# Twelve of 32 pieces of FFN weight rounding moved into the projections, and the attention's projection products placed apart

### What does this kernel compute?

```python
def xattn(x, cond):                       # x is layer-normed, (2048, 512)
    q = (x @ Wq + bq) / sqrt(32); k, v = split(cond @ Wkv + bkv)
    q = fq_sym(q, axis=head_dim); k = fq_sym(k, axis=head_dim)   # round(x / s) * s, s = max|x| / 127
    v = fq_sym(v, axis=tokens)
    attn = softmax(q @ k.T); attn = fq_unsigned(attn)            # s = max / 255
    return (attn @ v) @ Wp + bp
def ffn(x):                               # _qdot rounds both operands to e4m3, gives bf16
    hidden = gelu(_qdot(x, w_gating[0])) * _qdot(x, w_gating[1])
    return _qdot(hidden, w_linear)
x = x + xattn(layernorm(x), ctx)
out = x + ffn(layernorm(x))
```

### Which lines change?

The weights' 32 pieces are split. Pieces 0 to 8 are rounded beside the key tiles, at most one in a key tile, into a work area that lies in the unused part of `qint`; pieces 9 to 11 are rounded behind the quantisation of V, in the first two rows of `Wkv`; the block ends when all are stored. The attention block rounds the other 20: one in each query tile, at the place of the first of the two before, and a second one in query tiles 1, 5, 9 and 13. The key quantisation writes its quotient as int8 and leaves out the separate rounding, and `k_low` of the tile before stands behind the last key operation instead of ahead of the quotient. In the attention the second probability product moves from heads 12 and 13 to heads 11 and 12 (and its `scaled` with it), and the four projection products stand at heads 13, 14, 14 and 15 instead of two at 14 and two at 15; the residual's product stays with the last.

```diff
@@ projections
+    W_EARLY = 9
+    def piece_at(n):
+        return n - n // QUAD if n % QUAD != QUAD - 1 and n - n // QUAD < W_EARLY else None
+        k8 = v8
...
+        def w_in(m):
+            if m < W_EARLY:
+                return w_lent[:, m % 2 * W_COLS:(m % 2 + 1) * W_COLS]
+            return Wkv[:, m % 2, 0:W_COLS]
@@ gpsimd
+                def round_weights(m):
+                    pool.wait_ge(s_wabs, m + 1)
+                    nc.gpsimd.tensor_scalar(w_sig[:, :], w_sig[:, :], E4M3_LEAST, None, ALU.max).then_inc(s_wsig, 1)
+                    pool.wait_ge(s_wsig, m + 1)
+                    nc.gpsimd.tensor_tensor(w_in(m), w_in(m), w_sig[:, :], ALU.add).then_inc(s_wsum, 1)
+                    pool.wait_ge(s_wsum, m + 1)
+                    wait(pool, s_wout, m * 32)
+                    nc.gpsimd.tensor_tensor(w_out[:, :], w_in(m), w_sig[:, :], ALU.subtract).then_inc(s_wr, 1)
                 for n in range(NT):
...
+                    if piece_at(n) is not None:
+                        round_weights(piece_at(n))
...
                 for n in range(NT):
                     nc.gpsimd.tensor_tensor(Vf[:, n, :], Vf[:, n, :], row[:, :], ALU.mult).then_inc(s_vdiv, 1)
+                for m in range(W_EARLY, W_PIECES_FIRST):
+                    round_weights(m)
@@ scalar
+                def magnitudes(m):
+                    if m > 0 and m != W_EARLY:
+                        store_piece(m - 1)
+                    if m + 1 < W_PIECES_FIRST and m + 1 != W_EARLY:
+                        load_piece(m + 1)
+                    act.wait_ge(s_win[m % 2], 32 * (m // 2 + 1))
+                    nc.scalar.activation(w_sig[:, :], w_in(m), ACT.Abs, scale=E4M3_SHIFT).then_inc(s_wabs, 1)
...
                     nc.scalar.copy(krep[:, p, :, 0, :], kf[:, p, :, :]).then_inc(s_khi, 1)
+                    if piece_at(n) is not None and n > 0:
+                        magnitudes(piece_at(n))
...
                     nc.scalar.copy(vint[:, n, :], v8[:, n % 2, :]).then_inc(s_vint, 1)
+                for m in range(W_EARLY, W_PIECES_FIRST):
+                    magnitudes(m)
+                store_piece(W_PIECES_FIRST - 1)
                 act.wait_ge(s_q03T, 2)
                 act.wait_ge(s_vint, NT)
+                act.wait_ge(s_wout, 32 * W_PIECES_FIRST)
@@ vector, keys(n)
-                    if n > 0:
-                        k_low(n - 1)
                     dve.wait_ge(s_krecip, n + 1)
-                    nc.vector.tensor_tensor(k, k, krecip[:, :].unsqueeze(2).broadcast_to([P, H, HD]), ALU.mult).then_inc(s_kdiv, 1)
+                    nc.vector.tensor_tensor(k8[:, p, :].rearrange("p (h d) -> p h d", h=H), k, krecip[:, :].unsqueeze(2).broadcast_to([P, H, HD]), ALU.mult).then_inc(s_kdiv, 1)
...
-                    nc.vector.tensor_scalar(flat(kf, p), flat(kf, p), ROUND, -ROUND, ALU.add, ALU.add).then_inc(s_kround, 1)
-                    dve.wait_ge(s_kround, n + 1)
-                    nc.vector.tensor_tensor(k, k, kscale[:, :].unsqueeze(2).broadcast_to([P, H, HD]), ALU.mult).then_inc(s_kval, 1)
+                    nc.vector.tensor_tensor(k, k8[:, p, :].rearrange("p (h d) -> p h d", h=H),
+                                            kscale[:, :].unsqueeze(2).broadcast_to([P, H, HD]), ALU.mult).then_inc(s_kval, 1)
+                    if n > 0:
+                        k_low(n - 1)
@@ attention, gpsimd
-                    round_weights(2 * t)
+                    round_weights(piece_at(t))
                     split(NG * t + 1)
...
                     split(NG * t + 2)
-                    round_weights(2 * t + 1)
+                    if t in W_TWICE:
+                        round_weights(piece_at(t) + 1)
                     split(NG * t + 3)
@@ attention, tensor
-                    if t < NT and h in (12, 13):
-                        if h == 12 and t + 1 < NT:
+                    if t < NT and h in (11, 12):
+                        if h == 11 and t + 1 < NT:
                             pe.wait_ge(s_q3T, 2 * t + 3)
...
-                        pv(NG * t + 1, h - 12)
-                    if t > 0 and h in (14, 15):
-                        if h == 14 and t < NT:
+                        pv(NG * t + 1, h - 11)
+                    if t > 0 and h == 13:
+                        if t < NT:
                             pe.wait_ge(s_attn, NG * t + 2)
-                        project(t - 1, 2 * h - 28)
-                        project(t - 1, 2 * h - 27)
+                        project(t - 1, 0)
+                    if t > 0 and h == 14:
+                        project(t - 1, 1)
+                        project(t - 1, 2)
+                    if t > 0 and h == 15:
+                        project(t - 1, 3)
@@ attention, scalar
                     if t < NT and h == 7:
-                        weight_magnitudes(2 * t)
+                        weight_magnitudes(piece_at(t))
...
-                    if t < NT and h == 13:
+                    if t < NT and h == 12:
                         scaled(t, 1)
-                    if t < NT and h == 15:
-                        weight_magnitudes(2 * t + 1)
+                    if t in W_TWICE and h == 15:
+                        weight_magnitudes(piece_at(t) + 1)
```

More of the change, by code:

```diff
@@ L74, in carry, with gating_pieces, linear_pieces, projections @@
     eng.sem_inc(passed, 1)
-def projections(nc, x2, xT_d, cT_d, A_Wq, A_bq, A_Wkv, A_bkv, keep):
+W_PIECES = 2 * NT
+W_PIECES_FIRST = 12
+W_TWICE = (1, 5, 9, 13)
+WG_COLS = 2 * D * F // P // W_PIECES
+WL_COLS = F * D // P // W_PIECES
+W_COLS = WG_COLS + WL_COLS
+def gating_pieces(a):
+    return a.rearrange("a (b r) f -> (a b) (r f)", b=P // 2).rearrange("p (n c) -> n p c", c=WG_COLS)
+def linear_pieces(a):
+    return a.rearrange("(p r) f -> p (r f)", p=P).rearrange("p (n c) -> n p c", c=WL_COLS)
+def projections(nc, x2, xT_d, cT_d, A_Wq, A_bq, A_Wkv, A_bkv, A_wg, A_wl, wg_d, wl_d, keep):
     k3T, vint, vscale, vout, q_d, qlast, stats, ident, identb, qrep, q3T = keep
@@ L112, in projections @@
         v8 = sb("v8", [P, 2, D], I8)
+        k8 = v8
+        w_sig = sb("w_sig_first", [P, W_COLS], FP32)
+        w_out = sb("w_out_first", [P, W_COLS], BF16)
+        w_lent = qint[:, 3:NT - 1, :].rearrange("p n d -> p (n d)").bitcast(FP32)
+        wg_from, wl_from, wg_to, wl_to = gating_pieces(A_wg), linear_pieces(A_wl), gating_pieces(wg_d), linear_pieces(wl_d)
+        def w_in(m):
+            if m < W_EARLY:
+                return w_lent[:, m % 2 * W_COLS:(m % 2 + 1) * W_COLS]
+            return Wkv[:, m % 2, 0:W_COLS]
         vdiag = kf[:, 0, :, :].rearrange("p h d -> p (h d)").rearrange("p (c t) -> p c t", c=DC)
@@ L131, in projections @@
         s_kf, s_kmax, s_kscale, s_krecip = sem("k_biased"), sem("k_max"), sem("k_scale"), sem("k_recip")
-        s_kdiv, s_kround, s_kval = sem("k_divided"), sem("k_rounded"), sem("k_value")
+        s_kdiv, s_kval = sem("k_as_int8"), sem("k_value")
         s_khi, s_krest, s_kmid, s_klo = sem("k_hi"), sem("k_rest"), sem("k_mid"), sem("k_lo")
@@ L146, in projections @@
         s_v8, s_q0T, s_q03T = sem("v_as_int8"), sem("first_q_transposed_in_psum"), sem("first_q_transposed")
+        s_win = [sem(f"w_first_loaded{i}") for i in range(2)]
+        s_wabs, s_wsig, s_wsum, s_wr, s_wout = (sem("w_first_abs"), sem("w_first_sigma"), sem("w_first_summed"),
+                                                sem("w_first_rounded"), sem("w_first_stored"))
         s_stat, s_qrep0 = sem("q_stats"), sem("first_q_repeated")
@@ L245, in _, with load_piece, store_piece @@
                 act.dma_start(bq[:, :], A_bq.partition_broadcast(P)).then_inc(s_bqin, 16)
+                def load_piece(m):
+                    act.dma_start(w_in(m)[:, 0:WG_COLS], wg_from[m, :, :]).then_inc(s_win[m % 2], 16)
+                    act.dma_start(w_in(m)[:, WG_COLS:W_COLS], wl_from[m, :, :]).then_inc(s_win[m % 2], 16)
+                def store_piece(m):
+                    act.wait_ge(s_wr, m + 1)
+                    act.dma_start(wg_to[m, :, :], w_out[:, 0:WG_COLS]).then_inc(s_wout, 16)
+                    act.dma_start(wl_to[m, :, :], w_out[:, WG_COLS:W_COLS]).then_inc(s_wout, 16)
+                def magnitudes(m):
[5 more added lines that the diff above has]
+                    nc.scalar.activation(w_sig[:, :], w_in(m), ACT.Abs, scale=E4M3_SHIFT).then_inc(s_wabs, 1)
+                load_piece(0)
                 for n in range(NT):
@@ L251, in _ @@
                     nc.scalar.copy(krep[:, p, :, 0, :], kf[:, p, :, :]).then_inc(s_khi, 1)
+                    if piece_at(n) is not None and n > 0:
+                        magnitudes(piece_at(n))
                     act.wait_ge(s_krest, n + 1)
                     nc.scalar.copy(krep[:, p, :, 1, :], kf[:, p, :, :]).then_inc(s_kmid, 1)
+                    if n == 0:
+                        magnitudes(0)
                     if n == QUAD - 1:
@@ L258, in _ @@
                 nc.scalar.activation(std[:, :], mv[:, :, 1], ACT.Sqrt).then_inc(s_std, 1)
```

(36 more changed lines are left out.)

### Where does the old version spend its time?

How to read it: one execution, slowest core, us unless ns; L and a number is a source line. 1 busy time by engine, 2 the same in 40 slices (tenths; PEclk the granted TensorE clock), 3 DMA queues, 4 the chain that set the end, 5 groups by cost and what they waited for, 6 DMA issues and landing times. The chain is left out here.

```text
span 1141.5 us, 20522 instructions
## 1 busy us (share of the span) xinstructions
PE 909.7 (80%) x7267; PEld 402.7 (35%) x7284; DVE 963.8 (84%) x1608; ACT 863.3 (76%) x1273; POOL 592.7 (52%) x447
## 2 busy tenths in 40 slices
PE   7999997778788777778786787786878634999996
PEld 3444342233333333333333333333333222444442
DVE  4798897999999999999999999998999746676775
ACT  1111154999999998998999998998999705888886
POOL 1121170667877877877678778677786630000000
PEclk9999997677777777886887977867767877999998
DMA  8566523899999989999999999999999959000101
GB/s 266 124 155 155 123 73 92 144 178 179 182 170 194 185 163 199 173 183 185 182 184 182 186 185 183 162 197 154 189 175 167 182 171 334 35 3 36 38 31 44
DMA packets 471013, 175.15 MB, mean 153 GB/s; under 512 B 438656, under 2 KB 449408, under 8 KB 470912
## 3 DMA queue, kind: packets, MB, share of 16 engines
q1 hardware_dynamic: 461968, 148.94, 68.2%
q0 software_dynamic: 7936, 23.08, 6.7%
q10 hardware_dynamic: 1008, 1.84, 0.5%
HBM read 49.15 MB, written 15.60 MB: 57 GB/s over the span
## 5 line engine op out<-in xcount | busy, mean ns | idle before, releaser
L912 ACT ACTIVATE prob<-staged_scores,bias 128x2048 uint8<-128x2048 f32 (+1 forms) x256 | 513.0, 2004 | 50.0 <-DMA wordsT<-prob 29.2
L815 DVE CUSTOM_DVE_ANT_0 staged_scores<-scores_most,zero,stats 128x1536 f32<-128x1536 f32 x256 | 462.6, 1807 | 8.6 <-PE scores_most L726 8.2
L726 PE MATMUL scores_most<-k3T,q3T 96*128 96x512 bf16 x768 | 280.0, 486 | 4.7 <-ACTq L937 4.7
L641 POOL CAST probT<-wordsT 128x2048 uint16<-128x2048 uint8 x128 | 240.5, 1896 | 72.2 <-DMA wordsT<-prob 70.9
L815 DVE CUSTOM_DVE_ANT_0 staged_scores<-scores_last,zero,least 128x512 f32<-128x512 f32 x256 | 207.2, 809 | 45.8 <-PE scores_last L726 14.4
L726 PE MATMUL scores_last<-k3T,q3T 96*128 96x512 bf16 x256 | 123.7, 483 | 111.4 <-DVE floor L815 110.7
L680 PE MATMUL misc<-probT,vint 128*32 128x128 f16 x4096 | 108.9, 269 | 66.6 <-POOL probT L641 41.0
L680 PEld LDWEIGHTS misc<-probT,vint 128*32 128x32 f16 x4096 | 82.1, 120 | 145.2 <-issue 126.8
L726 PEld LDWEIGHTS scores_most<-k3T,q3T 96*128 96x128 bf16 x768 | 88.9, 116 | 110.2 <-issue 69.8
L622 POOL TENSOR_SCALAR w_sig<-w_sig 128x768 f32<-128x768 f32 x32 | 67.9, 2123 | 95.6 <-ACT w_sig L875 95.6
L726 PEld LDWEIGHTS scores_last<-k3T,q3T 96*128 96x128 bf16 x256 | 25.6, 100 | 185.1 <-DVE floor L815 164.9
(11 more groups left out here) (115 smaller groups left out, 1246.8 us busy)
## 6 DMA issues: line engine op xcount, KB each, us to landing
w_in<-in_L_ffn_w_gating_dram POOLq DMA_DIRECT2D x32, 256.0 KB, 3.1
x_in<-in_x_dram SPq DMA_DIRECT2D x16, 256.0 KB, 2.8
cols<-in_x_columns_dram SPq DMA_DIRECT2D x4, 1024.0 KB, 5.8
xres<-in_x_dram SPq DMA_DIRECT2D x16, 256.0 KB, 3.4
w_in<-in_L_ffn_w_linear_dram POOLq DMA_DIRECT2D x32, 128.0 KB, 3.2
wg_scratch<-w_out POOLq DMA_DIRECT2D x32, 128.0 KB, 2.2
x_scratch<-x POOLq DMA_DIRECT2D x16, 256.0 KB, 3.2
x1c<-x_scratch SPq DMA_DIRECT2D x4, 1024.0 KB, 10.5
```

The source lines that it names most:

```text
L641: nc.gpsimd.tensor_copy(halves_out[:, G % GROUPS_KEPT, j, :, :, :], word_bytes[:, i % 2, :, :, :]).then_inc(s_split, 1)
L726: nc.tensor.matmul(out, q3T[0:PARTS * HD, h, :], k3T[0:PARTS * HD, h, u * BANK:(u + 1) * BANK], start=True, stop=True).then_inc(s_scores, 1)
L815: return nc.vector.tensor_tensor_reduce(staged[:, T % STAGES, u * BANK:(u + n) * BANK], scores, zero[:, :].broadcast_to([P, n * BANK]), st ...
L912: nc.scalar.activation(out, src, ACT.Exp, bias=bias[:, T % 2:T % 2 + 1], scale=-1.0, accum_out=sums[:, t % 2, h:h + 1]).then_inc(s_exp, 1)
```

### What were the times without the change?

| | |
|---|---|
| median of 3 runs | 1141.48 us (1140.75 to 1145.92) |
| the profiled execution, own time | 1143.58 us |
| its span in the trace | 1141.5 us |
| granted TensorE clock, mean | 0.837 |
| busy: TensorE, VectorE, ScalarE, GpSimd | 909.7, 963.8, 863.3, 592.7 us |
| projections, attention, FFN (start of each, rounded) | 0, 188, 943 us |

### What was expected?

VectorE was taken to pace the attention stage, TensorE to be busy throughout the key phase. Terms: 1141.5 + 10 + 12.5 + 1 - 1.5 = 1163.5 us; predicted 1163 us, range 1146 to 1177.

### What happened to the run time?

The edit cost 3.7% of the run time.

The changed kernel takes 1186.26 us (median of 4 runs, 1184.55 to 1186.59) against 1143.70 us before (1140.75 to 1146.32). The ratio is 1.037, with an interval of 1.0336 to 1.0404: slower by 42.6 us. The profiled execution took 1186.19 us, its span is 1184.4 us.

A forecast was written before the change was run, and what follows sets the result against it.

The forecast's parts named there:

- The attention: Attention stage: second probability product at head 11 stalls VectorE some 2 us per query tile; net +10 to +18, taken +10 us.
- That bound of 15 us: Attention stage: VectorE paces it, so less rounding on GpSimd and ScalarE can give back about 15 us and no more.
- spreading the projection: Attention, each query tile: projection over three places removes VectorE's wait of 0.79 us, about 10 us in all.
- The pieces behind V: End of projections: three serial pieces of 7 us each from 176.4, then a store; block ends at 200 to 201, +12.5 us.
- The key phase: Key tiles: TensorE busy throughout, VectorE nearly so; nine roundings may slow VectorE, which loses a 0.43 us rounding per tile: +1 us.
- The end: End of the attention stage: one magnitude and a rounding leave, -1.5 us.
- strongest way to a kernel that isn't slower: Attention: GpSimd's cast comes in time for head 11, VectorE keeps 15 us; 1138 to 1140 us; faster 0.06, within 0.5% 0.14.

### Why was the prediction right in its direction and too low in its time?

The main cause of the 42.6 us: the weight pieces were put where they delay VectorE or a barrier, and the second probability product was put ahead of the cast it needs. In the trace the attention block begins 28.4 us later, 17.0 us of it for the three pieces behind V and 11.4 us for the nine beside the keys, and its VectorE stretch (from the first lowering of scores to the last floor) is 13.6 us longer.

**The attention: right in mechanism, near in size.** The prediction said that TensorE's wait for GpSimd's cast (1.52 us at head 12) would grow to about 4 us one head earlier, since the cast stands behind a rounding that ScalarE's magnitude at head 7 starts, and that VectorE would stall some 2 us in each query tile; net of the gains it took +10 us, the low end of its +10 to +18 (32 less 15 is 17, not 18). In one query tile the trace shows a wait of 2.90 us and stalls of 1.63 and 0.46 us; in all it is +13.6 us net. Swapping the cast and the rounding on GpSimd alone takes the stretch from 733.2 to 700.8 us and the kernel from 1186.3 to 1149.0 us. With all products back in their old places (heads 12 and 13, 14 and 15) and the new split of the weights the stretch is 706.2 us, against 719.6 us before the change, and the kernel takes 1157.4 us. So +13.6 is 27.0 us lost by the places, less 13.4 us won by 12 fewer pieces, near the prediction's 25 to 32 us gross and about 15 us to be had. That bound of 15 us was too low all the same: with the cast first the stretch is 18.8 us shorter than before, and of the 19.9 us that VectorE waited for TensorE inside it before, 0.7 us is left; counted from there the late cast costs 32.4 us. For spreading the projection the prediction gave about 10 us; no run has it alone, and the stretch with the cast first is only 5.4 us shorter than with the old places.

**The pieces behind V: right in mechanism, too small.** The prediction let the chain of three pieces start at the V casts' end, 7 us each, and took +12.5 us. Measured, with these three moved to the attention: the attention begins 17.0 us earlier and the kernel is 17.7 us faster. From the V casts' end to the last piece's last operation are 24.4 us instead of 21; the pieces stand 9.2 and 8.1 us apart. Missed were ScalarE's DMA issues, of 0.33 to 0.47 us each: four stand between the first piece's last operation and the next magnitude, and two behind the second piece. And two GpSimd operations (at 194.74 and 199.84) took 2.29 and 2.49 us where 1.8 and 2.1 us are usual, while the last query tiles were still on VectorE. The V casts themselves end 1.3 us later than in the run with the three pieces moved. The last store was sized rightly: the barrier falls 2.6 us behind the last operation, forecast were 2 to 3 us.

**The key phase: the step that failed.** The prediction saw TensorE busy throughout and VectorE nearly so, named the danger that nine roundings slow VectorE's operations, and priced it with the lost rounding at +1 us, without working it out. It was +10.7 us at the start of the last key tile's first VectorE operation (129.9 against 119.2 us). Key operations whose inputs both lie in SBUF grew from 0.63 to 0.69 us to 1.165 (quotient), 0.942 and 0.886 us in the mean, up to 2.29 us. TensorE, which before never waited for VectorE in that phase, waited 6.2 us for it, and its granted clock read 0.51 from 90 to 93 us, right after the longer wait. With GpSimd's operations beside the keys over 8 columns instead of 768 that last tile started at 119.6 us and the kernel was 13.2 us faster by the medians. With fills that read nothing, as many and nearly as long, it started at 122.3 us; the kernel was 9.9 us faster by the medians, 7.0 us when each is taken against the kernel before on its own chip. The rewritten key quantisation alone, on the kernel before, took 1139.4 us against the 1140.9 us of the kernel before, so it is not the cause. In sum the three took 18.6, 15.1 and 14.2 us against 10.9, 10.1 and 11.1 us before: 15.8 us more, and the rounding that fell away gives 6.8 us back. The warning was in the trace of before, in the int8 quotient of the query tiles (shortest, median, longest ns):

```profile
L413 DVE TENSOR_TENSOR qint<-qf,stats x11: 680/681/1481, 149.7 to 185.0; 128x512 int8<-128x512 f32 x11
```

The first five of these took 1.34 to 1.48 us while GpSimd multiplied V beside them, the six after it had ended 0.68 us.

The three key operations show that GpSimd's reads matter: they took 0.69 us in the mean in the kernel with the fills, where 22 of the 48 started under one, and 0.89 to 1.17 us in the one with operations that read. One quotient of 2.08 us started 0.27 us after a GpSimd operation of 1.81 us and ended 0.54 us after it, where 0.69 us is its time undisturbed. No run shows by what means GpSimd's operations hold VectorE's up.

**The end: no gain.** For the end of the attention stage the prediction took 1.5 us off, since a magnitude and a rounding leave it. What follows the last floor took 233.0 us against 232.0 us, 230.7 to 231.4 us in the runs with the cast first, with no pieces behind V, with 8 columns and with the old places, and 231.9 us with the fills. A single trace of each doesn't tell such a difference from chance.

**The sum.** Predicted +10, +12.5, +1 and -1.5 us, 22; measured 13.6 in the attention, 28.4 ahead of it (of which 17.0 are the three pieces and 11.4 the nine beside the keys and what they delay) and 1.0 behind. The 21 us that are missing are 10.4 for the key phase, 4.5 for the pieces behind V, 3.6 for the attention and 2.5 for the end. The time of 1186.3 us lies above the range's 1177.

The prediction's strongest way to a kernel that isn't slower, that the lighter GpSimd would bring its cast in time for head 11, didn't happen: GpSimd was lighter and idled 7.54 us ahead of the rounding, because the cast stood behind a rounding that waits for ScalarE. It does happen once the cast stands first, and even then the first block's 27 us leave the kernel at 1.0048 of before.

### What carries over to other kernels?

An engine's idle time is not room for work of any kind. Ask first what the new operations do to those of the engine that has none to spare: here three operations of 1.8 to 2.2 us on GpSimd, which read SBUF, stretched VectorE's key operations until TensorE waited for them, 10.7 us in all. When a consumer is moved earlier, find its producer in the other engine's queue and what stands ahead of it; moving one cast ahead of one rounding was worth 37 us. And price a tail of work ahead of a barrier with the DMA issues between its operations, not with the operations and the last landing alone.

### What did the runs show of the hardware?

A tiny VectorE operation with one SBUF input was held up as well, and by GpSimd's fills too, which read nothing. With fills in place of the rounding beside the keys, the key scale, a TENSOR_SCALAR of 128 x 16 fp32, took 540 ns in the mean, against 312 ns with the real rounding; the median beside the fills is 157 ns, but one took 1.98 us, and ended within 0.02 us of a fill of 2.00 us. The next instruction, a moments' aggregate of 0.18 us, is drawn out with it:

```profile
55.01 2.00 POOL L263 MEMSET w_sig_first<- 128x2280 int8 x1
55.05 1.98 DVE L472 TENSOR_SCALAR kscale<-kmax 128x16 f32<-128x16 f32 x1
55.17 1.87 DVE L474 BATCH_NORM_AGGREGATE mv<-bn 128x2 f32<-128x6 f32 x1
```

Whether the aggregate waits itself, or only behind the scale, isn't settled by this row. It isn't a matter of fills alone: in the changed kernel a TENSOR_SCALAR of the same size took 1.78 us beside a real rounding operation of 2.29 us and ended 0.03 us after it, and in the kernel before four of them took 1.23 to 1.24 us beside GpSimd's product for V, against 0.17 us alone.
